# Seven products in place of eight for the q/v projections of the second 1024 tokens

### Which function is being tuned?

```python
qkv = x @ W_qkv.T + b_qkv                  # only q and v are used; D = 1024
cq, cv = haar_wavedec(q, 3), haar_wavedec(v, 3)      # along the tokens, 3 levels
prod = [cq[j]*wq[j]*cv[j]*wv[j] for j in range(3)] + [cq[3]*cv[3]]
a = inverse_haar(prod)
x1 = layernorm(x + a @ W_out.T + b_out)
h = silu(x1 @ Wg.T) * (x1 @ Wu.T)          # hidden 3072, int8 weights / 127
y = layernorm(x1 + h @ Wd.T)
```

### What does the change do?

For u = 2, 3 a chunk's work is taken as a product of 2x2 blocks: the weights are q and v by the two halves of the contraction, the inputs the two halves of the contraction by the two blocks of tokens. Seven products of four matmuls each (M5, N2, M3, M1, Q4, M7, N6) take the place of eight. New beside them are: sums of the weights (slab_sum, slab_difference) and of the transformed inputs (x2_sum) on VectorE; for each chunk a copy of M5 to SBUF, a negated copy from bank C to bank D after M1, and copies of two banks to SBUF on ScalarE, and three subtractions in PSUM on VectorE (group_pre, group_final). The two halves of W_out for tile c-1 stand behind the second product of chunk c; the first chunk has none there. ScalarE takes LN1 tiles 0, 1, 2, 4, 6, 8, 9, 10 in place of 0 to 5, VectorE 3, 5, 7 in place of 6 to 10; tiles 11 to 15 stay. All transposes of x1 for the first half now wait for the last product and the last subtraction. In the listing the helpers for indices, semaphores and LN counts are left out.

```diff
 BLOCKS = ([(0, 0), (1, 0), (0, 1), (1, 1)] + [(c, u) for c in range(2, NCH) for u in (0, 1)]
-          + [(c, u) for c in range(NCH) for u in (2, 3)])
+          + [(c, u) for c in range(NCH) for u in (3, 2)])
...
 def _wout_bank(t, n):
-    return (4 if t <= 6 else (4, 0, 2)[t % 3]) + n
+    return (4 if t <= 7 else (0, 6, 2, 4, 6, 0, 2, 4)[t - 8]) + n
...
+GRP_ORDER = ("M5", "N2", "M3", "M1", "Q4", "M7", "N6")
+GRP_AB = (6, 2, 0)
+GRP_CD = (0, 6, 2)
...
+    def w2_block(c, b):
+        return slab[:, 2048 * c + 512 * b:2048 * c + 512 * (b + 1)]
+
+    def w2_sums(c):
+        return mix[:, c * TOK + 1024:(c + 1) * TOK].rearrange("p (s f) -> p s f", f=512)
+
+    def w2_form(c, m):
+        if m in ("M7", "N2"):
+            return w2_sums(c)[:, ("M7", "N2").index(m)]
+        if m == "M1":
+            return w6[c % 2]
+        return w2_block(c, {"M3": 0, "M5": 1, "N6": 2, "Q4": 3}[m])
...
             x_load(2 * c + 4)
             x_load(2 * c + 5)
-        e.wait_ge(s_hm, 2 * NT)
-        for t in range(NT):
+        e.wait_ge(s_gp, 7 * NCH)
+        e.wait_ge(s_gf, 2 * NCH)
+        for t in (0, 1, 2, 3, 5, 4, 7, 6) + tuple(range(8, NT)):
             if t == 8:
                 e.wait_ge(s_gu, _gu_done(NQ - 1, "N6u"))
-            e.wait_ge(s_x1, t + 1)
+            if t in ACT_LN:
+                e.wait_ge(s_x1a, ACT_LN.index(t) + 1)
...
         def wgu_load(j):
             w = wslot[j % 2]
             if j < 2:
-                e.wait_ge(s_proj, (48, 60)[j])
+                e.wait_ge(s_gp, (28, 49)[j])
...
+        def group_product(c, name):
+            bank = {"M5": "A", "M3": "A", "N2": "B", "Q4": "B", "M1": "C", "M7": "C", "N6": "D"}[name]
+            w, x = w2_form(c, name), x2_form(name)
+            for kk in range(4):
+                mm = e.matmul(pb[_grp_bank(c, bank)], w[:, 128 * kk:128 * (kk + 1)], x[:, kk, :],
+                              start=(name in ("M5", "N2") and kk == 0), stop=(kk == 3), skip_group_check=True)
+            mm.then_inc(s_gp, 1)
+
+        def group(c):
+            e.wait_ge(s_ws, 2 * c + 2)
+            if c == 0:
+                e.wait_ge(s_hev, 2 * NT)
+            elif c == 1:
+                e.wait_ge(s_q, 4 * 16)
+                e.wait_ge(s_pv, 2 * 16)
+            else:
+                e.wait_ge(s_q, 4 * (16 + 2 * (c - 2) + 2))
+                e.wait_ge(s_pv, 2 * (16 + 2 * (c - 2) + 1))
+            group_product(c, "M5")
+            group_product(c, "N2")
+            if c > 0:
+                wout_half(c - 1, 0)
+                wout_half(c - 1, 1)
+            e.wait_ge(s_x2, 1)
+            e.wait_ge(s_g5, c + 1)
+            group_product(c, "M3")
+            e.wait_ge(s_x2, 3)
+            e.wait_ge(s_w6, c + 1)
+            e.wait_ge(s_gw, c + 1)
+            group_product(c, "M1")
+            group_product(c, "Q4")
+            e.wait_ge(s_x2, 4)
+            e.wait_ge(s_gz, c + 1)
+            group_product(c, "M7")
+            e.wait_ge(s_x2, 5)
+            group_product(c, "N6")
+
...
-        def wout(t):
-            if t == 0:
+        def wout_half(t, n):
+            if t == 0 and n == 0:
                 e.wait_ge(s_mix, NINV * 8)
                 for kk in range(NCH):
                     e.wait_ge(s_wo[kk], 16)
+            if t > 0:
+                e.wait_ge(s_y1, 2 * (t - 1) + n + 1)
+            wout_mm(t, n, range(8)).then_inc(s_wout, 1)
+
...
         for c in range(NCH):
-            proj(16 + 2 * c)
-            proj(17 + 2 * c)
-            wout(c)
+            group(c)
+        wout_half(7, 0)
+        wout_half(7, 1)
         for t in range(8, NT):
             wout(t)
...
@@ -593,6 +707,8 @@
             else:
                 e.wait_ge(s_silu, 4 * j)
             e.wait_ge(s_wf, 3 * j + 2)
+            if j == 0:
+                e.wait_ge(s_y1, 2 * 12 + 2)
             product(j, "M5g")
             product(j, "N2g")
...
         def q_evict(b):
             c = BLOCKS[b][0]
-            e.wait_ge(s_proj, 2 * b + 1)
+            if b < 16:
+                e.wait_ge(s_proj, 2 * b + 1)
+                src = _tiles(pb[2 * (b % 2)])
+            elif b % 2 == 0:
+                e.wait_ge(s_gp, _grp_done(c, "M3"))
+                src = _tiles(pb[_grp_bank(c, "A")])
+            else:
+                e.wait_ge(s_gf, 2 * c + 1)
+                src = _tiles(pb[_grp_bank(c, "C")])
             if b >= 4:
                 e.wait_ge(s_pv, 2 * (b - 3))
...
+        def group_m5_copy(c):
+            e.wait_ge(s_gp, _grp_done(c, "M5"))
+            if c > 0:
+                e.wait_ge(s_gw, c)
+            e.activation(out=p5, in_=pb[_grp_bank(c, "A")], func=AF.Copy, bias=0.0, scale=1.0).then_inc(s_g5, 1)
+
+        def group_z_copy(c):
+            e.wait_ge(s_gp, _grp_done(c, "M1"))
+            e.wait_ge(s_pv, 2 * (15 + 2 * c) + (2 if c > 0 else 0))
+            e.activation(out=pb[_grp_bank(c, "D")], in_=pb[_grp_bank(c, "C")], func=AF.Copy,
+                         bias=0.0, scale=-1.0).then_inc(s_gz, 1)
+
+        def group_corner(c, i):
+            e.wait_ge(s_gp, _grp_done(c, ("M3", "Q4")[i]))
+            if c > 0:
+                e.wait_ge(s_gf, 2 * (c - 1) + 2 - i)
+            e.activation(out=(pa, pbc)[i], in_=pb[_grp_bank(c, "AB"[i])], func=AF.Copy,
+                         bias=0.0, scale=1.0).then_inc(s_gc, 1)
...
         e.wait_ge(s_memset, 1)
         for c in range(NCH):
+            if c > 0:
+                q_evict(15 + 2 * c)
+            group_m5_copy(c)
+            if c in (2, 4, 6):
+                ln_sums(c // 2 - 1)
+            elif c in (3, 5, 7):
+                ln_norm(c // 2 - 1)
+            group_z_copy(c)
             q_evict(16 + 2 * c)
-            if 0 < c <= NA:
-                ln_sums(c - 1)
-            q_evict(17 + 2 * c)
-            if 0 < c <= NA:
-                ln_norm(c - 1)
-        for t in range(NA, 11):
-            rstd(t)
+            group_corner(c, 0)
+            group_corner(c, 1)
+            if c == 6:
+                rstd(3)
+        q_evict(31)
+        ln_sums(4)
+        ln_norm(4)
+        rstd(5)
+        ln_sums(6)
+        ln_norm(6)
+        rstd(7)
+        for t in range(8, 11):
+            ln_sums(t)
+            ln_norm(t)
         e.activation(out=cons[:, 3:4], in_=cons[:, 0:1], func=AF.Silu, bias=0.0, scale=1.0).then_inc(s_table, 1)
...
+        def slab_sum(c, i):
+            for si in range(2):
+                e.wait_ge(s_slab[2 * c + si], 16)
+            w = slab[:, 2048 * c:2048 * (c + 1)].rearrange("p (b f) -> p b f", f=512)
+            if i == 0:
+                e.tensor_tensor(out=w2_sums(c), in0=w[:, 1:3], in1=w[:, 3:4].to_broadcast([128, 2, 512]),
+                                op=ALU.add).then_inc(s_ws, 1)
+            else:
+                e.wait_ge(s_ws, 2 * c + 1)
+                e.wait_ge(s_proj, 2 * BLOCKS.index((c, 1)) + 2)
+                e.tensor_tensor(out=w[:, 1:3], in0=w[:, 1:3], in1=w[:, 0:1].to_broadcast([128, 2, 512]),
+                                op=ALU.add).then_inc(s_ws, 1)
+
+        def slab_difference(c):
+            if c == 0:
+                e.wait_ge(s_hm, 2 * NT)
+            elif c >= 2:
+                e.wait_ge(s_gp, _grp_done(c - 2, "M1"))
+            e.tensor_tensor(out=w6[c % 2], in0=w2_block(c, 0), in1=w2_block(c, 3), op=ALU.subtract).then_inc(s_w6, 1)
+
+        def x2_sum(i):
+            e.wait_ge(s_hev, 2 * NT)
+            if i >= 3:
+                e.wait_ge(s_x2, i)
+            out, a, b = ((x2t[1], x2_block(0, 1), x2_block(1, 1)), (x2t[2], x2_block(1, 0), x2_block(0, 0)),
+                         (x2t[0], x2_block(0, 0), x2_block(1, 1)), (x2_block(1, 0), x2_block(1, 0), x2_block(1, 1)),
+                         (x2_block(0, 1), x2_block(0, 0), x2_block(0, 1)))[i]
+            e.tensor_tensor(out=out, in0=a, in1=b, op=ALU.subtract if i < 2 else ALU.add).then_inc(s_x2, 1)
+
+        def group_pre(c):
+            e.wait_ge(s_gp, _grp_done(c, "N2"))
+            e.wait_ge(s_g5, c + 1)
+            if c == 0:
+                e.wait_ge(s_q, 4 * 15)
+            else:
+                e.wait_ge(s_q, 4 * (16 + 2 * (c - 1) + 1))
+                e.wait_ge(s_gc, 2 * (c - 1) + 1)
+            e.tensor_tensor(out=pb[_grp_bank(c, "C")], in0=pb[_grp_bank(c, "B")], in1=p5,
+                            op=ALU.subtract).then_inc(s_gw, 1)
+
+        def group_final(c, i):
+            e.wait_ge(s_gp, _grp_done(c, ("M7", "N6")[i]))
+            e.wait_ge(s_gc, 2 * c + 2 - i)
+            bank = pb[_grp_bank(c, "CD"[i])]
+            e.tensor_tensor(out=bank, in0=bank, in1=(pbc, pa)[i], op=ALU.subtract).then_inc(s_gf, 1)
+
...
+        def y1_half(t, n):
+            e.wait_ge(s_xb[t], 16)
+            e.wait_ge(s_wout, 2 * t + n + 1)
+            e.tensor_tensor(out=xrt(t)[:, TG * n:TG * (n + 1)], in0=pb[_wout_bank(t, n)],
+                            in1=xrt(t)[:, TG * n:TG * (n + 1)], op=ALU.add).then_inc(s_y1, 1)
+
         def y1_add(t):
-            e.wait_ge(s_xb[t], 16)
```

(186 more changed lines are left out.)

45 lines of the change are left out of this document (24 added, 21 removed).

### Where does the old version spend its time?

How to read it: one execution, slowest core, us unless ns; L and a number is a source line. 1 busy time by engine, 2 the same in 40 slices (tenths; PEclk the granted TensorE clock), 3 DMA queues, 4 the chain that set the end, 5 groups by cost and what they waited for, 6 DMA issues and landing times.

```text
span 634.7 us, 10336 instructions; the slowest of 8 cores (633.5 to 634.7 us)
## 1 busy us (share of the span) xinstructions
PE 620.5 (98%) x3005; PEld 287.7 (45%) x3005; DVE 473.3 (75%) x751; ACT 273.6 (43%) x586; POOL 85.8 (14%) x131
## 2 busy tenths in 40 slices
PE   6999999999999999999999999999999999999995
PEld 2755544444444444444444444444444444444443
DVE  2365445364897889888899996888778778899954
ACT  2545536655014654555553112255546556521212
POOL 2750000400001111011001101221100100010101
PEclk9999999999999999999999999999999999999999
DMA  8999997799202933113207030412322231001211
GB/s 181 228 240 224 158 151 114 120 121 133 64 1 99 350 148 133 69 67 110 90 2 132 2 133 36 165 67 103 129 102 68 83 116 68 1 1 50 85 66 67
DMA packets 35239, 67.82 MB, mean 107 GB/s; under 512 B 19184, under 2 KB 19184, under 8 KB 34672
## 3 DMA queue, kind: packets, MB, share of 16 engines
q0 software_dynamic: 13248, 46.14, 29.5%
q1 hardware_dynamic: 21648, 20.98, 14.0%
q10 hardware_dynamic: 288, 0.03, 0.0%
HBM read 45.12 MB, written 8.39 MB: 84 GB/s over the span
## 4 chain that ended last, share of the span: by engine, by line
PE 95%; DMA 3%; DVE 1%; issue 1%; ACT 0%; SPq 0%; DVEq 0%; POOL 0%; ACTq 0%; POOLq 0%
PE pb L528 46%; PE pb L535 21%; PE pb L412 16%; PE pb L440 9%; DMA t_xr<-xn 2%; PE pb L432 2%; PE pb L398 1%; DMA t_w<-wgu 1%; PE pb L388 0%; DVE t_w L946 0%; DVE t_w L950 0%; ACT t_yb L802 0%; SPq L261 0%; DVE t_bst L911 0%; DVE t_xbf L861 0%
## 5 line engine op out<-in xcount | busy, mean ns | idle before, releaser
L528 PE MATMUL pb<-t_x1T,t_w 128*128 128x512 bf16 x768 | 174.1, 379 | 1.0 <-DVE t_w L950 1.0
L528 PEld LDWEIGHTS pb<-t_x1T,t_w 128*128 128x128 bf16 x768 | 74.8, 98 | 92.3 <-issue 3.1
L412 PE MATMUL pb<-t_xh,t_slab 128*128 128x512 bf16 x464 | 102.4, 379 | 0.0
L535 PE MATMUL pb<-t_wd,t_h 128*128 128x512 bf16 x384 | 85.5, 379 | 0.0
L769 ACT ACTIVATE t_sg<-pb 128x512 f32<-128x512 f32 x96 | 57.1, 595 | 29.0 <-DVE pb L1078 29.0
L412 PEld LDWEIGHTS pb<-t_xh,t_slab 128*128 128x128 bf16 x464 | 45.2, 98 | 53.1
L528 PE MATMUL pb<-t_tx,t_w 128*128 128x512 bf16 x288 | 66.1, 379 | 0.4 <-issue 0.2
L528 PE MATMUL pb<-t_x1n,t_w 128*128 128x512 bf16 x288 | 66.1, 379 | 0.0
L535 PE MATMUL pb<-t_tf,t_hs 128*128 128x512 bf16 (+1 forms) x300 | 65.1, 370 | 0.1
L535 PEld LDWEIGHTS pb<-t_wd,t_h 128*128 128x128 bf16 x384 | 37.5, 98 | 45.3
L440 PE MATMUL pb<-t_wo,t_mix 128*128 128x512 bf16 x256 | 56.6, 379 | 0.0
(11 more groups left out here) (100 smaller groups left out, 764.3 us busy)
## 6 DMA issues: line engine op xcount, KB each, us to landing
t_w<-wgu POOLq DMA_DIRECT2D x24, 768.0 KB, 4.5
t_xr<-xn SPq DMA_DIRECT2D x16, 512.0 KB, 13.9
t_xr<-bout POOLq DMA_DIRECT2D x16, 512.0 KB, 48.9
y<-t_yb SPq DMA_DIRECT2D x15, 512.0 KB, 2.7
t_w<-wgu POOLq DMA_DIRECT2D x24, 256.0 KB, 3.5
t_wd<-wd POOLq DMA_DIRECT2D x4, 1536.0 KB, 9.8
t_slab<-wq POOLq DMA_DIRECT2D x8, 256.0 KB, 13.7
t_slab<-wv POOLq DMA_DIRECT2D x8, 256.0 KB, 16.5
```

The source lines that it names most:

```text
L412: mm = e.matmul(pb[2 * (b % 2) + si], slabt(c, si)[:, 128 * kk:128 * (kk + 1)], xh[:, u // 2, kk, TG * (u % 2):TG * (u % 2 + 1)], start=(k ...
L528: mm = e.matmul(pb[bank], w[:, 128 * kk:128 * (kk + 1)], x[:, kk, :], start=(opens and kk == 0), stop=(kk == 3), skip_group_check=True)
L535: mm = e.matmul(out, left[:, c], right[:, c], start=(opens and c == 0), stop=(c == NK - 1), skip_group_check=True)
```

### What were the times without the change?

| | |
|---|---|
| time, median of 3 runs | 635.88 us (635.78 to 636.93) |
| the profiled execution: its own time, span | 636.29 us, 634.7 us |
| spans of the 8 cores | 633.5 to 634.7 us |
| mean granted TensorE clock of the cores | 0.994 to 0.998 |
| PE busy | 620.5 us (98%), 3005 matmuls |
| DVE (VectorE) busy | 473.3 us (75%) |
| ACT (ScalarE) busy | 273.6 us (43%) |
| POOL (GpSimd) busy | 85.8 us (14%) |
| chain that ended last | PE 95%, DMA 3%, DVE 1%, issue 1% |

### What happened to the run time?

New time over old: 0.9965, so close to no change.

The changed kernel takes 634.19 us (median of 7 runs, 633.68 to 635.02) beside 636.29 us for the kernel before on the same chip (7 runs, 635.78 to 636.93). The ratio is 0.9965 with a 95% interval of 0.9955 to 0.9976: 2.2 us faster, between 1.5 and 2.9 us.

A forecast was written before the change was run, and what follows sets the result against it. TensorE was taken to bound the kernel where the change acts. Sum: 635.9 - 6.8 (matmuls) + 1.2 (negated copy) + 2.1 (entry) + 0.5 (exit) = 632.9 us, range 630.8 to 635.6.

The forecast's parts named there:

- the four terms: Changes summed onto 635.9 us: -6.8 us matmuls, +1.2 us stalls before M7, +2.1 us at loop start, +0.5 us before gate/up.
- the exit: Before the first gate/up M1: later transposes, five LN1 tiles on ScalarE behind the last group just fit; perhaps +0.5 us.
- The matmuls: In the chunks: four of 48 matmuls go from each, 32 in all, every one on the path, -6.8 us.
- The room on the other engines: Per chunk of 9.4 us: VectorE comes to about 7 us, ScalarE to 8 or 9; both still fit.
- The negated copy before M7: Between M1 and M7 only Q4 (0.85 us) hides a 0.58 us copy plus hand-overs: 0.15 us a chunk, +1.2 us.
- The entry: Chunk 0: VectorE's sums and products delay M1 to near 83.8 us; TensorE has work only until 81.8 us, +2.1 us.
- The way to the other side: VectorE and ScalarE miss the 9.4 us pace, M1 or M7 waits 1 us or more, late exit: about 638 us.

### Why was the prediction right, and where it was not?

The kernel was forecast at 632.9 us, 3.0 us faster than its 635.9 us; it took 634.19 us, 2.1 us faster than 636.29 us on the same chip, inside the range given. The direction, the balance (most of the saved matmul time is given back) and the places of the waits were right. Three of the four terms came within 0.25 us. The fourth, the exit, was put down to the wrong engine and was 0.7 us too small, and that is most of what the forecast of 3.0 us had too much.

**The main cause.** TensorE bounds this part of the kernel, and the seven-product form takes 32 of its matmuls away: 32 x 0.216 = 6.91 us. The stretch from the first product of the second 1024 tokens to gate/up's first M1 fell by only 2.50 us, from 113.96 to 111.46 us, because TensorE now waits about 4.5 us in it for copies, subtractions and sums that the form needs. Both halves were shown on the chip. With the matmuls put back (N2 made twice, everything else kept) the stretch was 117.2 us, longer than before the change, and the kernel took 641.86 us beside 637.29 us of the kernel before. With the three waits removed by reordering alone, all but 0.6 us of them, it was 107.61 us, and the kernel took 631.04 us beside 636.99 us, a ratio of 0.9901 (0.9883 to 0.9919): the stretch was 6.35 us shorter than before the change, nearly all of the 6.9 us.

**The matmuls.** Forecast -6.8 us at 0.213 us each, measured -6.9 us: a matmul starts every 0.216 us (a product of four every 0.863 us). The forecast divided a window of 20.00 us by the 94 matmuls that it counts, and that count takes in matmuls that only reach into the window. The Trainium skill, page "TensorE: Matmul & The Clock Gate", section "Wait — 56ns, not 53.3ns?", gives 215.7 ns from start to start for 512 columns at 2.4 GHz; the trace agrees.

**The room on the other engines.** About 7 us a chunk was forecast for VectorE and 8 or 9 for ScalarE; the windows of two middle chunks show 6.7 for VectorE and 6.2 to 6.8 us for ScalarE, and the chunk with the statistics of tile 3 shows 8.1 and 7.1 us, each of 9.67. ScalarE's sum was too high, because it kept one LN1 tile in every chunk where the change leaves it half a tile. That both fit was right: in the third to the eighth chunk the copy of M5 and the first subtraction hide behind W_out, as forecast, and M3 and M1 start on the pace.

**The negated copy before M7.** Forecast 0.15 us a chunk, measured 0.18: M7 starts 1.05 us after Q4 where the pace is 0.86 (timeline of core 5). The chain is the end of M1, 0.15 us to ScalarE, a copy of 0.58 us, 0.15 us back. With M1 ahead of M3 from the third chunk on, so that eight matmuls hide this chain, the gap was gone, a chunk took 9.50 us in place of 9.67, and the stretch was 110.04 to 110.12 us.

**The entry.** Forecast +2.1 us, all of it ahead of M1 of the first chunk (its own figures, 83.8 less 81.8, give 2.0); measured 1.86: M3 of that chunk is 0.14 us late, its M1 1.43 and M1 of the second chunk 0.29. The first chunk was overrated by 0.5 us and the second left out, so part of the agreement is luck. The mechanism was right: VectorE works through sums of weights and inputs without a break until the subtraction that M1 needs. With two chunks' weight sums moved into the loop the first M1 was 0.26 us late, the second not at all, and the stretch was 1.46 us shorter.

**The exit.** This is the step that failed. The forecast had the transposes of x1 come later, which they do, and ScalarE's five LN1 tiles behind the last group as the tight part, with 0.5 us lost; measured were 1.17 us. ScalarE's tiles did fit: on core 5 its table was loaded at 184.6 us, before gate/up's first matmul at 184.91, and its copy of gate/up's M5 was done at 186.69 us, 1.8 us before the subtraction that reads it. VectorE was late. It had stood still for 3.46 us until the last transposes of x1 landed, since tile 7 was normalised only at 171.4 us, and it then took the statistics of tile 11 before its last residual addition. With those 1.5 us of statistics moved into the idle time, and nothing changed on ScalarE, gate/up's M1 came on time and the stretch was 110.28 us.

**The way to the other side.** It was said to end slower, near 638 us, if the hand-overs fell behind the pace, each M1 or M7 waiting 1 us or more. They do fall behind where W_out does not cover them, though not in that pattern. With W_out behind the last product of each chunk, VectorE's order changed to suit and no work added, the kernel took 642.04 us beside 636.99 us (ratio 1.0075): one pause of 3.13 us in the second chunk, 0.5 us in each later one, and on seven cores a lower clock after the pause. So the place of W_out between the second and the third product, with VectorE's order that goes with it, belongs to the gain as much as the missing product does.

### What carries over to other kernels?

Before a product is taken out of a stage that TensorE bounds, write down what each product of the new form waits for and how many matmuls stand in front of it: here a round trip through ScalarE needs more than four matmuls of 512 columns, and eight cover it. Price the first and the last pass of the loop by themselves; there the neighbour's work is missing and the setup stands in the queue, and they gave back 3.0 of the 4.5 us. An engine that is 70% busy in the loop can still be the one that the end waits for: look for its idle time just ahead of a late list, and move into it what depends on nothing.

### What did the runs show of the hardware?

A wait can cost more than its length. With W_out placed last, TensorE was without a matmul for 3.13 us in the second chunk. On seven of eight cores the granted clock then fell from 1.00 to 0.50, the lower of the two levels (1.2 in place of 2.4 GHz), and four matmuls took 1.7 us in place of 0.86; core 5 stayed there for some 7 us, six others for 3 to 4. On core 5 the clock fell within the pause, on core 6 only 1.3 us after TensorE had started again. Core 7, with the same pause, kept 1.00, and its stretch was 117.68 us against 118.65 to 119.98 us on the others. The pauses of 1.27 us at the entry and of 1.01 us at the exit of the changed kernel left the clock at 1.00 on all eight cores.

The Trainium skill, page "TensorE: Matmul & The Clock Gate", section "What's actually happening", says that the two levels are a gate that opens with activity and closes after idleness; the windows of the seven cores agree, and core 7 shows that a pause of this length does not always close it.
